# Half-width node one-hots and look-ups, and a second score column, in a graph-attention kernel with experts

## The chip, the cores and the metric

The kernel runs on one core of one Trainium2 chip. The metric is the device time of one execution in microseconds (us), lower is better. Below, TensorE, VectorE, ScalarE, GpSimd and SyncE are the core's five engines; in rows of the profile they are PE (its weight loads PEld), DVE, ACT, POOL and SP.

## The reference, cut to what matters

A graph-attention layer with 4 heads of 64 channels over 12500 nodes and 200000 edges sorted by destination, then a router and a two-of-six mixture of small experts. The part that the change touches is the attention:

```python
ft = (feat @ W).reshape(n, H, OUT)
e_src = sum(ft * w_att_src); e_dst = sum(ft * w_att_dst)
e = e_src[src] + e_dst[dst]
e = where(e >= 0, e, NEG_SLOPE * e)          # NEG_SLOPE = 0.2
ex = exp(e - emax[dst])                      # emax: largest e of a destination
a = ex / segment_sum(ex, dst)[dst] * dist
out = segment_sum(ft[src] * a, dst)
```

## The kernel before

The edges stand in 196 groups of 1024 (8 tiles of 128). The destinations stand in 98 blocks of 128 nodes. An item is a pair of a group and a block that meet: 293 of them, walked in order by a loop of 98 passes with 3 items each (`HI`). Destinations are dense at low numbers, so a block there has many groups; at the end there is about one group to a block, and most groups are cut by a block's border and give two items. Of such an item often only one half of the tiles (4 of 8) can hold edges of its block; a plan computed on the chip (`edge_tables`) marks that with a word `half` (0: all tiles, 1: the second half, 2: the first half).

One stage ahead, `features`, writes to DRAM a table with one row of 260 floats a node: 256 channels and 4 source scores. The main stage then runs five engines beside each other, tied by counting semaphores alone:

- GpSimd gathers the table rows of a group's 1024 edges, 8 indirect DMAs of 128 rows (line 971), into a ring of 4 slots. A slot is free when the items of the group four back have been multiplied: SyncE waits for that (line 959), starts the copy of the group's destinations to all partitions (line 931), and tells GpSimd. SyncE also announces a group whose rows and destinations have landed (lines 937 to 939).
- ScalarE compares a group's destinations with the block's node numbers (`onehot`, lines 1197 and 1200, two passes over 1024 elements): a one-hot of nodes by edges. It runs three items ahead.
- TensorE multiplies it with a table of 8 columns a node (`look_up`, line 1327): 8 tiles, each as three bf16 parts, 24 matmuls. The result holds for each edge its destination's score and the bound that stands in for emax. It runs two items ahead of the sums.
- VectorE, in `item`: adds the looked-up score to the gathered one (line 1016, for the next item), weighs by distance (line 1035), makes the leaky slope and subtracts the bound (lines 1021 and 1023, for the next item), multiplies the rows by the weights (line 1042; 8 tiles, or only the 4 that count), adds the last sums into SBUF (line 1058), and compares edges with nodes for the next item (`edge_onehot`, line 1005, two instructions of 4 tiles each, both always).
- ScalarE takes the exponential (lines 1205 and 1208).
- TensorE sums the weighted rows by destination (`sum_up`, line 1341; all tiles or only 4).

The order on TensorE is: look-ups of item k+2, then sums of item k. On VectorE, line 1016 for item k+1 waits for the look-ups of k+1 and comes ahead of the multiplication of item k in program order. Some blocks' finished sums are normalized between the items, and a router runs on them. A last stage runs the experts.

Of the kernel before, what the change touches and what calls it, by code (L numbers as in the profile page):

```python
# [8 lines left out]
ALU = mybir.AluOpType  # L9
# [16 lines left out]
ROW = D + HEADS  # L26
# [13 lines left out]
NODE_AT = LOOK_AT + 2 * NW  # L40
READY = NODE_AT + 2 * NW
# [271 lines left out]
def exact_bounds(nc, K, table, sched):  # L313
# [4 lines left out]
    with ExitStack() as ctx:  # L318
# [11 lines left out]
        def word(engine, reg, k, at, limit):  # L330

            engine.load([reg], sched[0:1, bass.ds(k * 2 + (NODE_AT + at), 1)])
            return engine.snap(reg, min_val=0, max_val=limit)
# [33 lines left out]
        def _(pe):  # L367
            far = pe.value_load(K.far_apart[0:1, 0:1], min_val=0, max_val=1)
            with pe.If(far > 0):
                with pe.Fori(0, NI) as k:  # L370
                    pe.wait_ge(gathered, 16 * GT * (k + 1))
                    for j in range(GT):
                        if j:
                            pe.wait_ge(maxed, k * GT + j)
                        for h in range(HEADS):
                            m = nc.tensor.transpose(ps[:, h * P:(h + 1) * P],
                                                    rows[:, j, D + h:D + h + 1].broadcast_to([P, P]), K.ident[:, :])
                        m.then_inc(spread, 1)
# [42 lines left out]
def edge_tables(nc, edges, K, sched):  # L421
# [3 lines left out]
    with ExitStack() as ctx:  # L425
# [5 lines left out]
        half = sb("half", [1, 320])  # L431
# [72 lines left out]
        def _(dve):  # L504
# [83 lines left out]
            column(SUMS_AT, 4, 3, half[:, 1:NW + 1])  # L588
            column(LOOK_AT, 2, 0, half[:, 1:NW + 1])
            column(LOOK_AT, 2, 1, flat[:, 3:NW + 3])  # L590
            column(NODE_AT, 2, 0, flat_g[:, 1:NW + 1])
            column(NODE_AT, 2, 1, flat[:, 1:NW + 1])
# [67 lines left out]
def constants(nc, K, W, att_src, att_dst):  # L660


    with ExitStack() as ctx:
# [30 lines left out]
        def _(dve):  # L694
# [10 lines left out]
            for c in range(2):  # L705
                st.did(nc.vector.tensor_reduce(K.wcat[:, c, D:D + 2 * HEADS],
                                               prod[:, c, :, :].rearrange("p i (h o) -> p (i h) o", h=HEADS),
                                               AX.X, ALU.add))


def features(nc, x, K, table):
# [3 lines left out]
    with ExitStack() as ctx:  # L715
# [82 lines left out]
        def _(act):  # L798
            def make_rows(q, h, it, more=True):
# [6 lines left out]
                for u in range(HB):  # L806
# [6 lines left out]
                    if u == 0 and it is not None:  # L813
# [4 lines left out]
                                         psF[k][:, D:D + 8], ACT.Copy).then_inc(scored, 1)  # L818
# [12 lines left out]
        def _(pe):  # L831
            def multiply(q, h, first=0):
# [11 lines left out]
                for u in range(HB):  # L844
# [8 lines left out]
                    for c in range(2):  # L853
                        m = nc.tensor.matmul(psF[k][:, 0:D + 8], xT[k][:, c * P:(c + 1) * P], K.wcat[:, c, :],
# [10 lines left out]
def main_stage(nc, K, table, x, sched, ydram, w, out):  # L865
# [3 lines left out]
    with ExitStack() as ctx:  # L869
# [13 lines left out]
        z = [sb(f"z{i}", [P, GT, HEADS]) for i in range(3)]  # L883
        msg = [sb(f"msg{i}", [P, GT, ROW]) for i in range(3)]
        sums = sb("sums", [P, AR, ROW])

# [26 lines left out]
        z_added, z_sloped = sem("z_added"), sem("z_sloped")  # L913
# [70 lines left out]
        def _(dve):  # L984
# [15 lines left out]
            def edge_onehot(q, h):  # L1000
# [3 lines left out]
                s = slice(h * HALF, (h + 1) * HALF)  # L1004
                v.scalar_tensor_tensor(  # L1005
                    by_edge[q][:, s, :],
                    K.dst_col[:, bass.ds(group, 1), s].rearrange("p a j -> p (a j)").unsqueeze(2).broadcast_to([P, HALF, P]),
                    less_base[:, bass.ds(block, 1)], K.row[:, :].unsqueeze(1).broadcast_to([P, HALF, P]),
                    ALU.add, ALU.is_equal).then_inc(edge_onehots, 1)

            def add_score(k, q):
# [4 lines left out]
                v.tensor_tensor(z[q][:, :, :], e_of(q)[:, :, 0:HEADS], rws[:, :, D:ROW], ALU.add).then_inc(z_added, 1)  # L1016

            def slope_score(k, q):
                zz = z[q][:, :, :]
                dve.wait_ge(z_added, k + 1)  # L1020
                v.scalar_tensor_tensor(zz, zz, SLOPE, zz, ALU.mult, ALU.max).then_inc(z_sloped, 1)
                dve.wait_ge(z_sloped, k + 1)
                v.tensor_tensor(zz, zz, e_of(q)[:, :, HEADS:8], ALU.subtract).then_inc(scored, 1)  # L1023

            def item(k, i):
# [9 lines left out]
                v.tensor_tensor(wd[i], msg[i][:, :, D:ROW], flat(K.dist_col[:, bass.ds(group, 1), :])  # L1035
                                .unsqueeze(2).broadcast_to([P, GT, HEADS]), ALU.mult).then_inc(wd_made, 1)
                slope_score(k + 1, after)
                half = dve.snap(words[i][3], min_val=0, max_val=2)
                for case, tiles in ((0, slice(0, GT)), (1, slice(HALF, GT)), (2, slice(0, HALF))):
                    with dve.If(half == case):  # L1040
                        dve.wait_ge(wd_made, k + 1)
                        v.tensor_tensor(  # L1042
                            msg[i][:, tiles, 0:D].rearrange("p j (h n) -> p j h n", h=HEADS),
                            rws[:, tiles, 0:D].rearrange("p j (h n) -> p j h n", h=HEADS),
                            wd[i][:, tiles, :].unsqueeze(3).broadcast_to([P, tiles.stop - tiles.start, HEADS, OUT]),
                            ALU.mult).then_inc(weighted, 1)
# [3 lines left out]
                edge_onehot(after, 0)  # L1050
                edge_onehot(after, 1)

            def add_sums(k, before, q):
# [4 lines left out]
                v.tensor_tensor(to, to, psA[q][:, 0:ROW], ALU.add).then_inc(added, 1)  # L1058
# [3 lines left out]
            def take_sums(pair, adds):  # L1062
# [4 lines left out]
                st.did(v.tensor_scalar(den[:, :, :], both[:, :, D:ROW], TINY, None, ALU.max))  # L1067
# [12 lines left out]
                st.did(v.tensor_copy(both, none[:, :].unsqueeze(2).broadcast_to([P, 2, ROW])))  # L1080
# [37 lines left out]
            rest, look = look_rest[:, :, :], K.look[:, :, :]  # L1118
            for n in range(3):
                part = look_parts[:, :, 8 * n:8 * n + 8]  # L1120
                st.did(v.tensor_copy(part, look if n == 0 else rest))
                st.settle()
                if n < 2:
                    st.did(v.tensor_tensor(rest, look if n == 0 else rest, part, ALU.subtract))
# [9 lines left out]
            edge_onehot(0, 0)  # L1134
            edge_onehot(0, 1)
# [33 lines left out]
        def _(act):  # L1169
            a = nc.scalar  # L1170
            words = [[act.alloc_register(f"act_word{q}{i}") for i in range(2)] for q in range(3)]
# [3 lines left out]
            def fetch(q, k):  # L1175
                act.load(words[q], plan[0:1, bass.ds(k * 2 + NODE_AT, 2)])

# [8 lines left out]
            def onehot(k, i, early=False):  # L1186
# [8 lines left out]
                else:  # L1195
                    act.wait_ge(group_ready, g + 1)
                a.activation(apart[i][:, :], drow[:, bass.ds(g % RING, 1), :].rearrange("p a n -> p (a n)"), ACT.Abs,  # L1197
                             bias=K.nid[:, bass.ds(b, 1)], scale=-1.0).then_inc(apart_made, 1)
                act.wait_ge(apart_made, k + 1)
                a.activation(by_node[i][:, :], apart[i][:, :], ACT.Relu, bias=one[:, 0:1], scale=-1.0)\  # L1200
                 .then_inc(node_onehots, 1)

            def exp_item(k, i):
                act.wait_ge(scored, k + 1)
                a.activation(z[i][:, :, :], z[i][:, :, :], ACT.Relu, scale=-1.0).then_inc(z_kept, 1)  # L1205
                act.wait_ge(z_kept, k + 1)
                act.wait_ge(summed, k + 1)
                a.activation(msg[i][:, :, D:ROW], z[i][:, :, :], ACT.Exp, scale=-1.0).then_inc(exped, 1)
# [104 lines left out]
        def _(pe):  # L1313
            t = nc.tensor
            words = [[pe.alloc_register(f"pe_word{q}{i}") for i in range(2)] for q in range(3)]
# [3 lines left out]
            def fetch(q, k):  # L1319
                pe.load(words[q], plan[0:1, bass.ds(k * 2 + LOOK_AT, 2)])  # L1320

            def look_up(k, i, b):

                pe.wait_ge(node_onehots, k + 1)
                for j in range(GT):
                    for n in range(3):
                        m = t.matmul(psE[i][:, 8 * j:8 * j + 8], by_node[i][:, j * P:(j + 1) * P],  # L1327
                                     look_parts[:, bass.ds(b, 1), 8 * n:8 * n + 8].rearrange("p a n -> p (a n)"),
                                     start=(n == 0), stop=(n == 2))
                m.then_inc(looked_up, 1)  # L1330

            def sum_up(k, i, half):


                for case, tiles in ((0, range(GT)), (1, range(GT // 2, GT)), (2, range(GT // 2))):
                    with pe.If(half == case):
                        pe.wait_ge(edge_onehots, 2 * k + 2)
# [578 lines left out]
```

## Time and profile before

| what | us |
|---|---|
| median of three runs | 4143.24 |
| lowest and highest run | 4138.2 to 4157.55 |
| the profiled execution | 4150.22 |
| its span, first to last instruction | 4148.4 |
| TensorE busy over the span | 2566.3 |
| VectorE busy | 1914.2 |
| ScalarE busy | 1508.1 |
| GpSimd busy | 2137.7 |

The profile is of one execution. Busy times of an engine add up its instructions; register, branch and semaphore instructions are not counted. "Idle before" is the time that the engine stood idle ahead of a group of instructions, with what ended it; "issue" means that nothing in the profile ended it, "remote" an event whose author the profile does not find, "SPq" SyncE's own queue. In a timeline each row has its start, its length, the engine, the line of code, the operation, what it writes and reads, and how many instructions are merged.

### The profile page before, as it was taken

The numbers are of one execution on the slowest core, as the hardware profiler recorded it, in microseconds if no ns is written. First come the engines' busy times: TensorE is split into PE (matmuls) and PEld (weight loads), VectorE is DVE, ScalarE is ACT, GpSimd is POOL, SyncE is SP. The second block draws the span as 40 slices with busy tenths as digits, with TensorE's granted clock in tenths as the row PEclk, the third lists the DMA queues.
The fourth block names the chain that finished last, engine by engine and source line by source line (L and its number), as shares of the span: only waits on it lengthen the run. The fifth ranks groups of instructions, "written<-read, shape, count | busy, mean of one in ns | idle before, by whom it ended". The sixth has DMA issues, their size and how long they took to land. (4 is left out here: it accounts for less than half of the span.)

```text
span 4148.4 us, 63209 instructions
## 1 busy us (share of the span) xinstructions
PE 2566.3 (62%) x15568; PEld 2013.7 (49%) x15569; DVE 1914.2 (46%) x4409; ACT 1508.1 (36%) x2731; POOL 2137.7 (52%) x2064
## 2 busy tenths in 40 slices
PE   2744455555565555555555556566666668999995
PEld 1633243443344343444444445444555457777774
DVE  4533333443444444444555556555656683333322
ACT  0631222222232332333333334344434444544442
POOL 0025555555554555445454454544444246777775
PEclk9976667767677677677767777677777879999998
DMA  3543434433343443334333343433343243454453
GB/s 102 160 125 116 118 112 118 120 116 115 116 129 108 119 121 108 107 105 121 114 118 106 111 126 114 118 115 115 118 119 120 72 62 68 80 81 79 81 81 52
DMA packets 231754, 444.52 MB, mean 107 GB/s; under 512 B 55832, under 2 KB 148796, under 8 KB 230783
## 3 DMA queue, kind: packets, MB, share of 16 engines
q0 software_dynamic: 114816, 262.31, 26.0%
q1 hardware_dynamic: 76924, 142.34, 11.1%
q10 hardware_dynamic: 39924, 38.86, 2.9%
q8 instruction: 33, 0.54, 0.1%
q14 instruction: 57, 0.47, 0.0%
HBM read 375.94 MB, written 68.81 MB: 107 GB/s over the span
## 5 line engine op out<-in xcount | busy, mean ns | idle before, releaser
L971 POOL DMA_INDIRECT m_rows<-table,src_col x1568 | 1547.9, 987 | 1664.3 <-SPq L959 962.5
L1341 PE MATMUL m_A<-m_msg,m_by_edge 128*128 128x260 f32 x3920 | 1322.7, 498 | 535.4 <-issue 304.6
L1341 PEld LDWEIGHTS m_A<-m_msg,m_by_edge 128*128 128x128 f32 x3920 | 961.9, 253 | 805.8 <-issue 580.5
L1327 PE MATMUL m_E<-m_look_parts,m_by_node 128*128 x7104 | 300.5, 167 | 652.3 <-issue 635.2
L1016 DVE TENSOR_TENSOR m_z<-m_E,m_rows 128x32 f32<-128x32 f32 x295 | 56.2, 190 | 1335.7 <-remote 1191.8
L1327 PEld LDWEIGHTS m_E<-m_look_parts,m_by_node 128*128 128x128 bf16 x7104 | 264.6, 99 | 764.2 <-issue 729.8
L1042 DVE TENSOR_TENSOR m_msg<-m_rows,m_A 128x2048 f32<-128x2048 f32 (+1 forms) x294 | 568.1, 1932 | 114.4 <-issue 114.4
L1205 ACT ACTIVATE m_z<-m_z 128x32 f32<-128x32 f32 x295 | 67.5, 229 | 1063.0 <-DVE m_z L1023 791.9
L1197 ACT ACTIVATE m_apart<-m_drow,nid 128x1024 bf16 x297 | 341.1, 1148 | 291.6 <-issue 159.2
L1005 DVE SCALAR_TENSOR_TENSOR m_by_edge<-dst_col,m_less_base,row 128x512 f32<-128x512 f32 x590 | 416.7, 748 | 2.8 <-issue 2.7
L1547 POOL DMA_INDIRECT out<-x_con,x_to_i x206 | 329.2, 1598 | 107.8 <-issue 76.1
L1200 ACT ACTIVATE m_by_node<-m_apart,m_one 128x1024 bf16<-128x1024 bf16 x297 | 341.0, 1148 | 10.0
L1714 DVE TENSOR_TENSOR x_con<-x_X,x_b 128x512 f32<-128x512 f32 x103 | 71.3, 692 | 389.3 <-DMA out<-x_con,x_to_i 354.5
L1538 POOL DMA_INDIRECT x_yr<-ydram,x_from_i x206 | 205.4, 997 | 66.0 <-issue 61.9
L1828 PE MATMUL x_H<-x_yT,x_c 128*128 128x256 f32 x824 | 201.2, 387 | 12.6 <-issue 9.8
L1839 PE MATMUL x_X<-x_c,x_h 128*128 128x256 f32 x824 | 196.1, 381 | 3.8 <-DVEq L1721 3.0
L1828 PE MATMUL x_G<-x_h,x_c 128*128 128x256 f32 x824 | 196.3, 381 | 3.0 <-issue 3.0
L1773 ACT ACTIVATE x_h<-x_H,x_b 128x256 f32<-128x256 f32 x206 | 86.4, 470 | 299.1 <-PE x_H L1828 282.6
L1763 ACT ACTIVATE x_c<-x_w 128x512 f32 x309 | 182.7, 627 | 6.1 <-DVEq L1695 5.1
L1828 PEld LDWEIGHTS x_H<-x_yT,x_c 128*128 128x128 f32 x824 | 148.9, 191 | 43.9 <-issue 27.1
L1839 PEld LDWEIGHTS x_X<-x_c,x_h 128*128 128x128 f32 x824 | 157.1, 191 | 26.3 <-issue 4.9
L1828 PEld LDWEIGHTS x_G<-x_h,x_c 128*128 128x128 f32 x824 | 157.4, 191 | 24.9 <-issue 3.3
(244 smaller groups left out, 2309.4 us busy)
## 6 DMA issues: line engine op xcount, KB each, us to landing
m_drow<-edges SPq DMA_DIRECT2D x196, 512.0 KB
m_rows<-table,src_col POOLq DMA_INDIRECT x1568
ydram<-m_y ACTq DMA_DIRECT2D x49, 264.0 KB
table<-f_rowbuf SPq DMA_DIRECT2D x14, 910.0 KB, 5.4
m_xb<-in_x ACTq DMA_DIRECT2D x48, 256.0 KB
out<-m_x ACTq DMA_DIRECT2D x48, 256.0 KB
f_xin<-in_x SPq DMA_DIRECT2D x13, 896.0 KB, 6.6
x_w<-in_L_ffn_expert_w SPq DMA_DIRECT2D x18, 256.0 KB, 5.7
```

What stands on the lines that cost most here:

```text
L971: nc.gpsimd.indirect_dma_start(rows[:, g % RING, j, :], None, table, bass.IndirectOffsetOnAxis(ap=K.src_col[:, g, j:j + 1], axis=0)).then_ ...
L1005: v.scalar_tensor_tensor(by_edge[q][:, s, :], K.dst_col[:, bass.ds(group, 1), s].rearrange("p a j -> p (a j)").unsqueeze(2).broadcast_to([ ...
L1042: v.tensor_tensor(msg[i][:, tiles, 0:D].rearrange("p j (h n) -> p j h n", h=HEADS), rws[:, tiles, 0:D].rearrange("p j (h n) -> p j h n", h ...
L1197: a.activation(apart[i][:, :], drow[:, bass.ds(g % RING, 1), :].rearrange("p a n -> p (a n)"), ACT.Abs, bias=K.nid[:, bass.ds(b, 1)], scal ...
L1200: a.activation(by_node[i][:, :], apart[i][:, :], ACT.Relu, bias=one[:, 0:1], scale=-1.0)\
L1327: m = t.matmul(psE[i][:, 8 * j:8 * j + 8], by_node[i][:, j * P:(j + 1) * P], look_parts[:, bass.ds(b, 1), 8 * n:8 * n + 8].rearrange("p a ...
L1341: m = t.matmul(psA[i][:, 0:ROW], by_edge[i][:, j, :], msg[i][:, j, :], start=(j == tiles[0]), stop=(j == tiles[-1]))
L1538: g.indirect_dma_start(yr[t % YR][:, i, :], None, ydram, bass.IndirectOffsetOnAxis(ap=from_i[:, 2 * t + i:2 * t + i + 1], axis=0))\
L1547: g.indirect_dma_start(out, bass.IndirectOffsetOnAxis(ap=to_i[:, 2 * t + i:2 * t + i + 1], axis=0), con[t % CR][:, i, :], None, bounds_che ...
L1763: a.activation(into[t % 2][:, :, :].rearrange("p c n -> p (c n)"), of[:, bass.ds(expert(t), 1), :, :].rearrange("p e c n -> p (e c n)"), A ...
L1828: i = t_.matmul(ps[t % 2][:, m * TILE:(m + 1) * TILE], weight[t % 2][:, c, m * P:(m + 1) * P], of[t % 2][:, c, :], start=(c == 0), stop=(c ...
L1839: m = t_.matmul(psX[t % 2][:, i * D:(i + 1) * D], h2[t % 2][:, c, i * P:(i + 1) * P], c3[t % 2][:, c, :], start=(c == 0), stop=(c == 1))
```

## The change

- Each table row has 264 floats: 256 channels, 4 source scores times the slope, and 4 source scores. The looked-up columns are likewise the slope times the destination score less the bound, and the score less the bound. One addition of 8 columns gives both branches of the leaky slope, and one maximum picks the larger: the old pair of slope and subtraction (lines 1021 and 1023) becomes one instruction.
- The plan has one more word in the parts for TensorE's look-ups and ScalarE, and another code for the half: `only` is 8 (all tiles), 4 (tiles 4 to 7) or 0 (tiles 0 to 3), so it serves as an offset as well.
- VectorE's edge comparison is one instruction, of 8 tiles or of the 4 that count. The multiplication has two cases in place of three.
- ScalarE's node comparison (both passes) and TensorE's look-ups take only the 4 tiles that count. The other tiles of the look-ups' result keep what an earlier item left there; nothing uses it.

The diff, cut to its core:

```diff
-ROW = D + HEADS
+ROW = D + 2 * HEADS
+MSG = D + HEADS
+NF = D + 3 * HEADS
...
+            st.did(v.tensor_scalar(only[:, :], half[:, :], -float(GT // 2), float(GT), ALU.mult, ALU.add))
...
-            def edge_onehot(q, h):
+            def edge_onehot(q):
...
+                with dve.If(only == GT):
+                    compare(slice(0, GT), GT)
+                with dve.Else():
+                    compare(bass.ds(dve.snap(words[q][3], min_val=0, max_val=HALF), HALF), HALF)
...
-                v.tensor_tensor(z[q][:, :, :], e_of(q)[:, :, 0:HEADS], rws[:, :, D:ROW], ALU.add).then_inc(z_added, 1)
+                v.tensor_tensor(z[q][:, :, :], e_of(q), rws[:, :, D:ROW], ALU.add).then_inc(z_added, 1)
 
             def slope_score(k, q):
-                zz = z[q][:, :, :]
                 dve.wait_ge(z_added, k + 1)
-                v.scalar_tensor_tensor(zz, zz, SLOPE, zz, ALU.mult, ALU.max).then_inc(z_sloped, 1)
-                dve.wait_ge(z_sloped, k + 1)
-                v.tensor_tensor(zz, zz, e_of(q)[:, :, HEADS:8], ALU.subtract).then_inc(scored, 1)
+                v.tensor_tensor(z[q][:, :, 0:HEADS], z[q][:, :, 0:HEADS], z[q][:, :, HEADS:2 * HEADS], ALU.max)\
+                 .then_inc(scored, 1)
...
-                half = dve.snap(words[i][3], min_val=0, max_val=2)
-                for case, tiles in ((0, slice(0, GT)), (1, slice(HALF, GT)), (2, slice(0, HALF))):
-                    with dve.If(half == case):
+                with dve.If(only == GT):
+                    multiply(slice(0, GT), GT)
+                with dve.Else():
+                    multiply(bass.ds(dve.snap(words[i][3], min_val=0, max_val=HALF), HALF), HALF)
...
+                    with act.If(act.snap(words[i][2], min_val=0, max_val=GT) == GT):
+                        compare(slice(0, GE))
+                    with act.Else():
+                        compare(bass.ds(act.snap(words[i][2], min_val=0, max_val=GT // 2) * P, GE // 2))
...
+                    for case, tiles in ((GT, range(GT)), (GT // 2, range(GT // 2, GT)), (0, range(GT // 2))):
+                        with pe.If(only == case):
+                            products(tiles)
```

## Rows read from the trace of the kernel before

**Rows 1.** Waits: engine, line, what ended the wait: total us, times, longest.
```profile
DVE m_z L1016 <- remote: 1191.8, 126, 18.2
POOL m_rows L971 <- SPq L959: 962.5, 125, 15.5
ACT m_z L1205 <- DVE m_z L1023: 791.9, 171, 19.2
...
PE m_E L1327 <- issue: 635.2, 503, 8.4
```

**Rows 2.** Waits of SyncE's queue alone, same columns.
```profile
SPq L959 <- DVE m_msg L1042: 1961.5, 141, 22.6
```

**Rows 3.** Timeline, 1103 to 1112 us, an early stretch, four of its rows.
```profile
1103.67 0.95 POOL L971 DMA_INDIRECT m_rows<-table,src_col  x1 [0.30 <-issue]
...
1107.51 0.46 PE L1327 MATMUL m_E<-m_look_parts,m_by_node 128*128 x12 [1.23 <-issue]
...
1107.72 0.19 DVE L1016 TENSOR_TENSOR m_z<-m_E,m_rows 128x32 f32<-128x32 f32 x1 [17.18 <-remote]
...
1111.78 1.01 POOL L971 DMA_INDIRECT m_rows<-table,src_col  x1 [7.16 <-SPq L959]
```

**Rows 4.** Timeline, 2917 to 2928 us, a late stretch, five of its rows.
```profile
2917.63 2.29 DVE L1042 TENSOR_TENSOR m_msg<-m_rows,m_A 128x2048 f32<-128x2048 f32 x1 [0.23 <-issue]
...
2920.02 5.35 PE L1341 MATMUL m_A<-m_msg,m_by_edge 128*128 128x260 f32 x16 [3.06 <-DVE m_msg L1042]
...
2920.17 1.41 DVE L1005 SCALAR_TENSOR_TENSOR m_by_edge<-dst_col,m_less_base,row 128x512 f32<-128x512 f32 x2
...
2920.73 1.02 POOL L971 DMA_INDIRECT m_rows<-table,src_col  x1 [6.24 <-SPq L959]
...
2927.14 1.22 DVE L1042 TENSOR_TENSOR m_msg<-m_rows,m_A 128x1024 f32<-128x1024 f32 x1 [0.90 <-issue]
```

**Rows 5.** Groups by line and shape, whole span: count | busy us, mean ns | idle before.
```profile
L971 POOL DMA_INDIRECT m_rows<-table,src_col x1568 | 1547.9, 987 | 1664.3 <-SPq L959 962.5 <-issue 701.9
...
L1042 DVE TENSOR_TENSOR m_msg<-m_rows,m_A 128x2048 f32<-128x2048 f32 x196 | 448.4, 2288 | 42.5 <-issue 42.5
L1005 DVE SCALAR_TENSOR_TENSOR m_by_edge<-dst_col,m_less_base,row 128x512 f32<-128x512 f32 x590 | 416.7, 748 | 2.8 <-issue 2.7
...
L1327 PE MATMUL m_E<-m_look_parts,m_by_node 128*128 x7104 | 300.5, 167 | 652.3 <-issue 635.2 <-ACT m_by_node L1200 16.0
...
L1058 DVE TENSOR_TENSOR m_sums<-m_sums,m_A 128x260 f32 x296 | 124.0, 419 | 5.6 <-issue 3.7 <-PE m_A L1341 1.9
L1042 DVE TENSOR_TENSOR m_msg<-m_rows,m_A 128x1024 f32<-128x1024 f32 x98 | 119.7, 1221 | 71.9 <-issue 71.9
...
L1035 DVE TENSOR_TENSOR m_A<-m_msg,dist_col 128x32 f32<-128x32 f32 x294 | 58.5, 199 | 11.8
L1016 DVE TENSOR_TENSOR m_z<-m_E,m_rows 128x32 f32<-128x32 f32 x295 | 56.2, 190 | 1335.7 <-remote 1191.8 <-issue 124.6 <-PE m_E L1327 18.9
L1023 DVE TENSOR_TENSOR m_z<-m_z,m_E 128x32 f32<-128x32 f32 x295 | 55.2, 187 | 10.2
L1021 DVE SCALAR_TENSOR_TENSOR m_z<-m_z 128x32 f32<-128x32 f32 x295 | 55.0, 186 | 0.0
```

**Rows 6.** Line 971 by stretches: stretch, length, busy (count), TensorE clock, DMA share, GB/s.
```profile
500.00:900.00 400.00, 224.89 (x230) 0.69 0.40 117
...
2800.00:3200.00 400.00, 193.38 (x194) 0.77 0.39 117
```

**Rows 7.** Line 1042 by the same stretches.
```profile
500.00:900.00 400.00, 70.85 (x33) 0.69 0.40 117
...
2800.00:3200.00 400.00, 84.05 (x47) 0.77 0.39 117
```

**Rows 8.** DMA queues of the whole span: packets, MB, share of 16 engines' time.
```profile
q8 instruction: 33, 0.54, 0.1%
q14 instruction: 57, 0.47, 0.0%
```

More of the change, by code:

```diff
@@ L430, in edge_tables @@
         in_second, in_first = sb("in_second", [P, 1]), sb("in_first", [P, 1])
-        half = sb("half", [1, 320])
+        half, only = sb("half", [1, 320]), sb("only", [1, 320])
         ones = sb("ones", [P, 1])
@@ L882, in main_stage @@
         one = sb("one", [P, 1])
-        z = [sb(f"z{i}", [P, GT, HEADS]) for i in range(3)]
-        msg = [sb(f"msg{i}", [P, GT, ROW]) for i in range(3)]
-        sums = sb("sums", [P, AR, ROW])
+        z = [sb(f"z{i}", [P, GT, 2 * HEADS]) for i in range(3)]
+        msg = [sb(f"msg{i}", [P, GT, MSG]) for i in range(3)]
+        sums = sb("sums", [P, AR, MSG])
         r1, rb = sb("r1", [P, 2, RH]), sb("rb", [P, 1])
@@ L1049, in item @@
                 add_sums(k, before, after)
[L1050 to L1051 removed]
+                edge_onehot(after)
             def add_sums(k, before, q):
@@ L1117, in _ @@
             st = Steps(dve, look_steps)
-            rest, look = look_rest[:, :, :], K.look[:, :, :]
+            rest = look_rest[:, :, :]
+            ends, bound = K.look[:, :, 0:HEADS], K.look[:, :, HEADS:2 * HEADS]
+            st.did(v.scalar_tensor_tensor(rest[:, :, 0:HEADS], ends, SLOPE, bound, ALU.mult, ALU.subtract))
+            st.did(v.tensor_tensor(rest[:, :, HEADS:2 * HEADS], ends, bound, ALU.subtract))
+            st.settle()
             for n in range(3):
                 part = look_parts[:, :, 8 * n:8 * n + 8]
-                st.did(v.tensor_copy(part, look if n == 0 else rest))
+                st.did(v.tensor_copy(part, rest))
                 st.settle()
                 if n < 2:
-                    st.did(v.tensor_tensor(rest, look if n == 0 else rest, part, ALU.subtract))
+                    st.did(v.tensor_tensor(rest, rest, part, ALU.subtract))
                     st.settle()
@@ L1170, in _ @@
             a = nc.scalar
-            words = [[act.alloc_register(f"act_word{q}{i}") for i in range(2)] for q in range(3)]
+            words = [[act.alloc_register(f"act_word{q}{i}") for i in range(3)] for q in range(3)]
             done, routed, ready_pairs, due_pairs, group_of, due_now = [
@@ L1314, in _ @@
             t = nc.tensor
-            words = [[pe.alloc_register(f"pe_word{q}{i}") for i in range(2)] for q in range(3)]
+            words = [[pe.alloc_register(f"pe_word{q}{i}") for i in range(3)] for q in range(3)]
             done, routed, ready_pairs, due_pairs, due_now = [
@@ L1319, in fetch, with look_up, products @@
             def fetch(q, k):
[L1320 to L1330, printed above, removed]
+                pe.load(words[q], plan[0:1, bass.ds(k * 3 + LOOK_AT, 3)])
+            def look_up(k, i, b, only=None):
+                def products(tiles):
+                    pe.wait_ge(node_onehots, k + 1)
+                    for j in tiles:
+                        for n in range(3):
+                            m = t.matmul(psE[i][:, 8 * j:8 * j + 8], by_node[i][:, j * P:(j + 1) * P],
+                                         look_parts[:, bass.ds(b, 1), 8 * n:8 * n + 8].rearrange("p a n -> p (a n)"),
+                                         start=(n == 0), stop=(n == 2))
+                    m.then_inc(looked_up, 1)
+                if only is None:
+                    products(range(GT))
+                else:
+                    for case, tiles in ((GT, range(GT)), (GT // 2, range(GT // 2, GT)), (0, range(GT // 2))):
+                        with pe.If(only == case):
+                            products(tiles)
             def sum_up(k, i, half):
```

104 lines of the change are left out of this document (58 added, 46 removed).

## The prediction, made before the changed kernel ran

> **What bounds the kernel now.** I read the waits first, because no engine is busy all the time. The span's largest wait on VectorE is ahead of line 1016: 1191.8 us in 126 waits; on GpSimd it is the wait for a free slot: 962.5 us in 125 waits [rows 1]. The reader is to see that these two belong together. A slot is opened by the multiplication of line 1042, for which SyncE's queue waited 1961.5 us [rows 2], and line 1016 stands ahead of that multiplication in VectorE's order. GpSimd's own pace doesn't change here: 1568 gathers at 0.987 us [rows 5] and 0.30 us between two [rows 3] are 2018 us, and with the 962.5 us for slots 2980 us. So the gathers set the length of the main stage, and what a change there can win is part of the 962.5 us.
>
> Then the timeline, for what line 1016 waits for. Early, the last gather of a run is issued at 1103.67; TensorE's look-ups, which had come one by one with gaps of a microsecond and more, come in one burst at 1107.51, and line 1016 starts 0.2 us later, after 17.18 us; the next gather starts 4 us after that [rows 3]. In all TensorE stood 635.2 us ahead of line 1327 in 503 pauses of 1.26 us on average, and no semaphore ended them [rows 1]. So the look-ups crawl while gathers land, and the loop is: gathers, crawl until they have landed, look-ups, lines 1016 to 1042, slot, gathers. In the late stretch a full item's multiplication takes 2.29 us and the slot wait is 6.24 us [rows 4].
>
> Last, what a half item costs on the clock. Between 500 and 900 us there are 230 gathers, 28.75 groups, and 33 multiplications in 70.85 us; at 2.288 and 1.221 us that makes 4.4 half ones. Between 2800 and 3200 us there are 194 gathers, 24.25 groups, and 47 multiplications in 84.05 us: 22.0 half ones [rows 5 to 7]. The two equations, 28.75 g + 4.4 h = 400 and 24.25 g + 22.0 h = 400, give 13.4 us for a group with a full item and 3.4 us for each half item more (with a block's normalization in it). There are 98 half items [rows 5], so some 335 us hang on them.
>
> **The change, part by part.** The sum is made against the profiled execution, 4150.2 us, 7 us over the median.
>
> Full items, 196. Lines 1021 and 1023 (0.186 and 0.187 us) become one of 0.187; the addition of line 1016 doubles its width. VectorE's two multiplications give (2.288 - 1.221) / 1024 = 1.04 ns an element, so 32 more are 0.03 us: 0.16 us less ahead of each multiplication [rows 5]. The two edge comparisons took 1.41 us together [rows 4]; one of 1024 elements is 0.748 + 512 x 1.04 ns = 1.28 us by the same slope: 0.13 us less, but behind the multiplication, where it counts only if the next item is ready. If only items on which a slot hangs count: 125 x 0.16 = 20 us. If all counts: 196 x 0.29 = 57 us. I take 30, near the lower end, since VectorE has 1191.8 us of waits that swallow the rest.
>
> Half items, 98. Again 0.16 us. The edge comparison goes from 1.41 to 0.748 us: 0.66. The idle time ahead of a half multiplication is 71.9 / 98 = 0.73 us against 42.5 / 196 = 0.22 for a full one [rows 5], so two skipped cases at most cost 0.51 us, 0.26 each; with two cases in place of three I take 0.48 us there, 0.25 less. Together 1.07 us of VectorE's 4.54 us for such an item (lines 1016, 1035, 1021, 1023, 1042, 1058 and 1005 sum to 3.81, and the 0.73 of idle). The item costs 3.4 us on the clock, three quarters of VectorE's time for it, so I let three quarters through: 0.80 x 98 = 79 us. Bounds: 0, if VectorE then only waits longer for the look-ups, and 105.
>
> Look-ups. 98 x 12 of the 7104 matmuls go, 16.6%. If TensorE's pauses ahead of line 1327 shrink in proportion, 105 us. What ends the crawl is the landing of the gathers and not the look-ups' end, which speaks for 0. Half items stand mostly in the late stretch, where the crawl is shorter. I take a third, 35 us.
>
> ScalarE's comparisons. Two passes of 98 items are halved, but ScalarE itself waits 791.9 us for VectorE at line 1205 [rows 1], and it compares three items ahead. I cost this at nothing; the cover is that wait, and ScalarE's new branch is under it as well.
>
> Branches. Each item gets a case distinction on VectorE ahead of the edge comparison, one on ScalarE, and three on TensorE ahead of and behind the look-ups. The price is the 0.26 us above. TensorE's sequencer goes through them while the engine is still in a sum (5.35 us for a full one [rows 4]); VectorE's goes through its one while the engine multiplies. Queued behind TensorE's cases are the look-ups that line 1016 waits for. I take one exposed skip for each half item, 98 x 0.26 = 25 us lost; bounds 0, and three for each of 294 items, 229 us.
>
> Small things. Some six short VectorE instructions more ahead of the loop, at 0.186 to 0.419 us [rows 5]: 2 us lost. Table rows grow from 1040 to 1056 bytes, 1.5%. The DMA engines are busy for 0.39 to 0.40 of the time [rows 6] and GpSimd's issue does not depend on the row's length, so 0; if landing grew in step, 1.5% of 1547.9 us, 23 us lost.
>
> Sum: -30 - 79 - 35 + 25 + 2 = -117 us. From 4150.2 that is 4033, from the median **4026 us**. With the ends of each term that help, -267, and with those that hurt, +260; I don't expect them together, and the forecast's own range is 3960 to 4120.
>
> **The rivals.**
>
> (a) The landing decides. If line 1016 is always released when the gathers have landed, shorter work on VectorE and TensorE only makes longer waits. Left are the 20 us of the shortened score and the 27 us of branches and set-up: 4143 + 7 = 4150 us, no change. For it: the early rows [rows 3]. Against: a half item costs 3.4 us now, which it would not if the landing hid it.
>
> (b) Late like early. A group costs 400 / 24.25 = 16.5 us late and 400 / 28.75 = 13.9 us early, although gathers take equally long; early, two groups are often gathered back to back. If the late look-ups, with 24 instructions less in half items, get through before the crawl begins, a slot opens while GpSimd is still at work, and the late half of the groups, 98, gains up to 2.6 us each: 255 us more, 3771 us; with half of that, 3900.
>
> (c) Branches on the path, slower. If TensorE's sequencer isn't ahead, because it stood at the wait for the multiplication just before, then all three cases lie between sum and look-ups, and each item pays 0.78 us: +229 - 30 - 79 + 2 = +122, 4265 us. It decides once more than about 1.5 skips an item are exposed. For it: the half multiplication shows its 0.51 us openly [rows 5]. Against: two thirds of the sums are full, with 5.35 us of cover where TensorE runs slowly [rows 4].
>
> (d) Code that is not at hand, slower. TensorE's loop body grows by 48 look-up matmuls an item, most of them jumped over. If each jump had to fetch code, and that took one of today's pauses of 1.26 us, 294 items would pay 370 us: 4143 - 117 + 370 = 4396 us. Against it: the sums' three cases are jumped over in the same way now, for 294 items, and the whole span has 33 + 57 = 90 packets of instructions [rows 8], too few for one per item.
> The Trainium skill, "Runtime: NRT & Kernel Launch", section "Instruction fetch mechanics", says that a taken branch to a place outside the pages held makes the engine wait for a DMA fetch; by that rule this change, which is made of branches, would lose as in (d), and the packets of this trace do not show such fetches in the loop.
>
> That the change does not do what it says is hardly possible in one respect: the marks that it extends are the ones that already give 98 half multiplications [rows 5].
>
> **How the numbers follow.** Forecast 0.59, (a) 0.16, (b) 0.12, (c) 0.10, (d) 0.03. About 0.5% of the time, 21 us, can be told from no change here. Faster by more is the forecast and (b), 0.71; within it (a), 0.16; slower (c) and (d), 0.13. The range 3900 to 4150 holds the forecast, (a) and the nearer half of (b), about 0.8.
>
> **What would show it.** In the changed profile line 1327 has about 5930 matmuls; if the waits ahead of it fall from 635.2 us by less than 35, the third term is wrong. The slot wait of line 971 falls from 962.5 to about 845; if it stays while VectorE's busy time falls, (a) holds. The edge comparison shows 98 instructions near 0.75 us and 196 near 1.28. Idle time ahead of the half comparison or of the half look-ups with "issue" shows (c); more instruction packets show (d). If the late stretch has more than 26 groups in 400 us, (b) is at work. The prediction is wrong above all if the crawl of the look-ups depends on something other than how many of them there are.

## The result, and the profile after

The changed kernel took 4072.37 us in the median (4057.51 to 4089.46), the kernel before 4151.27 beside it: a ratio of 0.9807, 95% interval 0.9781 to 0.9833, 79 us less. The forecast was 117 us less. The profiled execution took 4067.63 us, its span 4065.9.

Waits of the kernel after, in the columns of [rows 1]; the last row is SyncE's queue [rows 2]:

```profile
DVE m_z L1031 <- remote: 1131.0, 122, 26.3
POOL m_rows L979 <- SPq L967: 812.3, 122, 15.9
...
ACT m_z L1235 <- DVE m_z L1035: 677.9, 114, 24.3
...
PE m_E L1358 <- issue: 476.5, 374, 6.3
...
SPq L967 <- DVE m_msg L1055: 1858.2, 151, 21.2
```

Groups by line and shape of the kernel after, in the columns of [rows 5]. Line 979 is the gather, 1055 the multiplication, 1015 the edge comparison, 1358 the look-ups, 1031 and 1035 the addition and the maximum of the scores:

```profile
L979 POOL DMA_INDIRECT m_rows<-table,src_col x1568 | 1609.5, 1026 | 1515.5 <-SPq L967 812.3 <-issue 702.9 <-remote 0.3
...
L1055 DVE TENSOR_TENSOR m_msg<-m_rows,m_A 128x2048 f32<-128x2048 f32 x196 | 448.5, 2288 | 37.4 <-issue 35.6
L1358 PE MATMUL m_E<-m_look_parts,m_by_node 128*128 x5928 | 256.7, 167 | 542.5 <-issue 476.5 <-ACT m_by_node L1222 65.3
L1015 DVE SCALAR_TENSOR_TENSOR m_by_edge<-dst_col,m_less_base,row 128x1024 f32<-128x1024 f32 x197 | 252.3, 1281 | 19.6 <-issue 19.5
...
L1055 DVE TENSOR_TENSOR m_msg<-m_rows,m_A x98 | 119.7, 1221 | 105.8 <-issue 105.8
L1015 DVE SCALAR_TENSOR_TENSOR m_by_edge<-dst_col,m_less_base,row 128x512 f32 x98 | 73.4, 749 | 3.3 <-issue 3.1
...
L1031 DVE TENSOR_TENSOR m_z<-m_E,m_rows 128x64 f32<-128x64 f32 x295 | 66.1, 224 | 1337.5 <-remote 1131.0 <-issue 105.5 <-PE m_E L1358 99.8
...
L1035 DVE TENSOR_TENSOR m_z<-m_z 128x32 f32<-128x32 f32 x295 | 55.2, 187 | 0.1
```

Line 979 in the late stretch of [rows 6], and the instruction queues of [rows 8], both of the kernel after:

```profile
2800.00:3200.00 400.00, 198.08 (x192) 0.77 0.41 120
```

```profile
q8 instruction: 33, 0.54, 0.1%
q14 instruction: 58, 0.48, 0.0%
```

The slot wait fell from 962.5 to 812.3 us, 150 us, and that is where the gain is. But it is not all kept: the gathers themselves grew from 1547.9 to 1609.5 us, 62 us, which the prediction had ruled out. That leaves 88 us, close to the 82.5 us by which the two spans differ. The timeline of the kernel after (start, length, engine, line) shows where the longer gathers come from:

```profile
1000.04 1.28 DVE L1015 SCALAR_TENSOR_TENSOR m_by_edge<-dst_col,m_less_base,row 128x1024 f32<-128x1024 f32 x1
...
1000.60 1.55 POOL L979 DMA_INDIRECT m_rows<-table,src_col  x1 [0.30 <-issue]
...
1006.25 2.29 DVE L1055 TENSOR_TENSOR m_msg<-m_rows,m_A 128x2048 f32<-128x2048 f32 x1 [0.17 <-issue]
...
1007.49 0.96 POOL L979 DMA_INDIRECT m_rows<-table,src_col  x1 [0.30 <-issue]
```

The gather that starts inside the 1.28 us comparison takes 1.55 us and ends 0.83 us after the comparison's end; one that starts inside the multiplication, which lasts longer, takes its usual 0.96. Before the change the gather inside the two shorter comparisons took 1.02 us [rows 4]. The same holds for all 1568 gathers of the kernel after: the 168 that start inside a full comparison take 1.50 us on average, the 242 that start inside a multiplication and the 885 that start beside no VectorE instruction 0.955. The Trainium skill, "SBUF — State Buffer", section "Who interferes with whom", says that a VectorE instruction with two inputs in SBUF contends with a GpSimd instruction that reads SBUF, and that one with at most one such input, outside the two-port modes, does not. The trace agrees: the comparison reads destinations and numbers, both in SBUF; the multiplication reads its weights from PSUM (`m_A`). The gathers do take longer for it, 62 us in all. That the kernel as a whole loses by a longer comparison does not follow: the runs below say otherwise.

### The profile page after: what moved, and what is told of

It reads as the page before. It is cut to its first block and busy times, and to the rows that moved or that the text cites. A ratio compares the mean times of both kernels' runs of the same rounds, so it can differ in the third digit from the quotient of the medians.

```text
span 4065.9 us, 62336 instructions
## 1 busy us (share of the span) xinstructions
PE 2524.4 (62%) x14394; PEld 1989.4 (49%) x14395; DVE 1788.7 (44%) x3825; ACT 1426.9 (35%) x2731; POOL 2199.7 (54%) x2064
## 5 line engine op out<-in xcount | busy, mean ns | idle before, releaser
L979 POOL DMA_INDIRECT m_rows<-table,src_col x1568 | 1609.5, 1026 | 1515.5 <-SPq L967 812.3
L1379 PEld LDWEIGHTS m_A<-m_msg,m_by_edge 128*128 128x128 f32 x3920 | 976.0, 256 | 804.3 <-issue 593.0
L1031 DVE TENSOR_TENSOR m_z<-m_E,m_rows 128x64 f32<-128x64 f32 x295 | 66.1, 224 | 1337.5 <-remote 1131.0
L1358 PE MATMUL m_E<-m_look_parts,m_by_node 128*128 x5928 | 256.7, 167 | 542.5 <-issue 476.5
L1358 PEld LDWEIGHTS m_E<-m_look_parts,m_by_node 128*128 128x128 bf16 x5928 | 227.2, 99 | 623.6 <-issue 586.0
L1219 ACT ACTIVATE m_apart<-m_drow,nid 128x1024 bf16 (+1 forms) x297 | 299.2, 1008 | 434.2 <-issue 319.2
L1015 DVE SCALAR_TENSOR_TENSOR m_by_edge<-dst_col,m_less_base,row 128x1024 f32<-128x1024 f32 (+1 forms) x295 | 325.7, 1104 | 22.9 <-issue 22.6
L1222 ACT ACTIVATE m_by_node<-m_apart,m_one 128x1024 bf16<-128x1024 bf16 (+1 forms) x297 | 299.2, 1007 | 19.5 <-issue 2.2
```

Of the source, the lines that this page charges most:

```text
L979: nc.gpsimd.indirect_dma_start(rows[:, g % RING, j, :], None, table, bass.IndirectOffsetOnAxis(ap=K.src_col[:, g, j:j + 1], axis=0)).then_ ...
L1015: v.scalar_tensor_tensor(by_edge[q][:, tiles, :], K.dst_col[:, bass.ds(group, 1), tiles].rearrange("p a j -> p (a j)").unsqueeze(2).broadc ...
L1219: a.activation(apart[i][:, edges], drow[:, bass.ds(g % RING, 1), edges].rearrange("p a n -> p (a n)"), ACT.Abs, bias=K.nid[:, bass.ds(b, 1 ...
L1222: a.activation(by_node[i][:, edges], apart[i][:, edges], ACT.Relu, bias=one[:, 0:1], scale=-1.0)\
L1379: m = t.matmul(psA[i][:, 0:MSG], by_edge[i][:, j, :], msg[i][:, j, :], start=(j == tiles[0]), stop=(j == tiles[-1]))
```

## The experiments

All ratios are to the kernel before, run beside each. That kernel itself took 4143 us beside the first four runs and 4080 to 4088 beside the others, so runs of different sessions are compared by their ratios, and with room for some 0.7% (the account of e8 to e10 below says why). Sessions: e1 to e4; e8 to e11; f1 to f3; g1.

| run | ratio [interval] | median us | gathers us | VectorE busy us |
|---|---|---|---|---|
| after | 0.9807 [0.9781, 0.9833] | 4072.37 | 1609.5 | 1788.7 |
| e1_split | 0.9987 [0.9973, 1.0001] | 4132.81 | 1529.0 | 1813.4 |
| e2_all_nodes | 0.9814 [0.9791, 0.9838] | 4060.79 | 1598.8 | 1788.8 |
| e3_act_all | 0.9819 [0.9788, 0.985] | 4063.89 | 1602.0 | 1788.6 |
| e4_cases_all | 0.9942 [0.9921, 0.9962] | 4112.93 | 1604.1 | 1789.7 |
| e8_split_late | 1.0055 [1.0033, 1.0077] | 4104.8 | 1534.2 | 1812.4 |
| e9_before_late | 1.0072 [1.0046, 1.0098] | 4107.68 | 1549.5 | 1913.7 |
| e10_nodes_late | 0.9885 [0.9859, 0.9911] | 4035.85 | 1602.3 | 1787.2 |
| e11_one_seven | 0.9903 [0.9879, 0.9926] | 4044.36 | 1612.9 | 1809.9 |
| f1_split_spread_first | 1.0052 [1.0027, 1.0077] | 4103.2 | 1550.6 | 1811.7 |
| f2_before_spread_first | 0.9988 [0.9965, 1.0012] | 4079.09 | 1558.1 | 1915.4 |
| f3_before_one_compare | 0.9671 [0.9635, 0.9706] | 3949.93 | 1647.4 | 1876.8 |
| g1_after_full_compare | 0.9675 [0.9651, 0.9699] | 3959.91 | 1642.2 | 1832.5 |

### One part of the change undone at a time

**e1_split**: the full comparison as two instructions of four tiles again, everything else as after the change.

```diff
                 with dve.If(only == GT):
-                    compare(slice(0, GT), GT)
+                    for t in range(0, GT, 4):
+                        c = compare(slice(t, t + 4), 4)
+                    c.then_inc(edge_onehots, 1)
```

> The changed kernel, with the full edge comparison again as two instructions of 4 tiles (half items keep one). Theory: GpSimd's first gather of a group starts while VectorE is in the edge comparison and has to wait for its end; two short instructions leave a gap, one long one does not. The first gather then falls from 1.27 us on average to about 1.02, GpSimd's gathers from 1609 to about 1550 us, and the time from 0.981 of the kernel before to 0.968 to 0.975, although VectorE spends 196 x 0.13 = 26 us more. Rival: the longer gather is hidden by what the loop waits for anyway; then the ratio stays at 0.981 or rises to 0.987 with VectorE's 26 us.

Measured 0.9987, the whole gain gone; both expectations fall. The gathers are fast again, as expected, but the slots come late. A wait and two groups of e1_split:

```profile
POOL m_rows L979 <- SPq L967: 947.8, 142, 15.6
```

```profile
L979 POOL DMA_INDIRECT m_rows<-table,src_col x1568 | 1529.0, 975 | 1651.5 <-SPq L967 947.8 <-issue 703.1 <-remote 0.6
...
L1015 DVE SCALAR_TENSOR_TENSOR m_by_edge<-dst_col,m_less_base,row 128x512 f32<-128x512 f32 x394 | 277.8, 747 | 2.3 <-issue 2.3
```

VectorE works only 25 us more than after the change (1813.4 against 1788.7), and the time is 69 us longer than e3_act_all's in the same session (e3 has the change's own ratio, see below). So everything else in the change, taken together, brings nothing that can be measured. The rows of 264 floats don't slow the gathers either: 0.975 us here, 0.987 with 260.

**e2_all_nodes**: look-ups and node comparisons of all 8 tiles for every item, without TensorE's and ScalarE's cases. **e3_act_all**: only ScalarE's comparison of all. **e4_cases_all**: TensorE's three cases stay, each with all 8 tiles.

```diff
 e2:
-look_up(k + 2, (i + 2) % 3, pe.snap(words[i][1], min_val=0, max_val=NB), pe.snap(words[i][2], min_val=0, max_val=GT))
+look_up(k + 2, (i + 2) % 3, pe.snap(words[i][1], min_val=0, max_val=NB))
 e2 and e3:
...
-                    with act.If(act.snap(words[i][2], min_val=0, max_val=GT) == GT):
-                        compare(slice(0, GE))
-                    with act.Else():
-                        compare(bass.ds(act.snap(words[i][2], min_val=0, max_val=GT // 2) * P, GE // 2))
+                compare(slice(0, GE))
 e4:
-                    for case, tiles in ((GT, range(GT)), (GT // 2, range(GT // 2, GT)), (0, range(GT // 2))):
+                    for case in (GT, GT // 2, 0):
                         with pe.If(only == case):
-                            products(tiles)
+                            products(range(GT))
```

> The changed kernel without its half look-ups and half node comparisons: TensorE again 24 look-up matmuls for every item without cases, ScalarE again both passes over 1024. What is left is the second score column and the half edge comparison. By the prediction's terms (look-ups 35 us, branches 25 us lost) little changes: ratio to the kernel before 0.983. If the look-ups carry the gain (rival, 80 to 105 us), it goes back to 1.00 or above; if landing decides everything, it stays at 0.981.

> The changed kernel with ScalarE comparing all 1024 edges of each item again; TensorE's look-ups stay half. Theory: ScalarE's comparison lies under its waits, ratio 0.981 as the changed kernel. Rival: the 2 x 0.43 us of a half item lie ahead of the look-ups on the path, 98 x 0.85 = 83 us slower, ratio 1.00.

> The changed kernel, but each of TensorE's three cases does all 8 tiles, so that the branches and the longer code stay and no matmul is saved. Against the run without cases and with whole look-ups this gives the price of the branches: 25 us by the prediction, so a ratio about 0.006 above that run's; if the branches are covered, the same ratio; if they lie on the path, 150 us and a ratio 0.036 above it. Against the changed kernel it gives what 24 look-up matmuls less in a half item are worth.

e2 has 0.9814 and e3 0.9819, both the change's own ratio, as expected: the half node comparisons on ScalarE are worth nothing, and the half look-ups nothing net. e4 shows why, with twice the price of branches that was expected. Its branches without fewer matmuls cost 4112.93 - 4060.79 = 52 us against e2, 0.18 us for each of 294 items; the 1176 matmuls saved give back 4112.93 - 4063.89 = 49 us against e3. Both differences stand within one session. (e4 keeps ScalarE's half comparisons, which e2 and e3 lack; by e3 they count for nothing.) The wait ahead of e4's look-ups:

```profile
PE m_E L1358 <- issue: 468.7, 372, 5.1
```

### Is it VectorE's time, the delay of the gathers, or the length of the comparison?

The next thought was that a held-back first gather leaves TensorE more time before the gathers slow it. e8, e9 and e10 were to delay the gathers by themselves; in e11 VectorE has the same count and time as in e1, with one long instruction.

```diff
 e8 (on e1_split), e9 (on before), e10 (on e2_all_nodes):
                     pool.wait_ge(slot_free, g - RING + 1)
+                    for _ in range(12):
+                        pool.wait_ge(gathered[g % RING], 16 * GT * (g // RING))
 e11 (on e1_split):
-                    for t in range(0, GT, 4):
-                        c = compare(slice(t, t + 4), 4)
+                    for t, n in ((0, 1), (1, GT - 1)):
+                        c = compare(slice(t, t + n), n)
```

> e1_split (the full edge comparison as two instructions of four tiles, ratio 0.9987) with twelve waits on a semaphore that has long come, on GpSimd ahead of each group's first gather, which hold the gathers back by about 0.6 us (an estimate) and touch nothing on VectorE. Theory that the one long comparison helps because it holds GpSimd's first gather back (1.27 us in the mean after the change, 1.00 in e1_split), so that TensorE gets more of its products through before the gathers slow it: the ratio goes back to 0.978 to 0.986, and the wait for a free slot on SyncE's queue falls from 947.8 us to below 860. Rival, that the gain of the one comparison is VectorE's own 0.22 us less per full item (196 of them, 43 us): the ratio stays at 0.998 to 1.012, the delay being lost or hidden.

> The kernel before with the same twelve waits ahead of each group's first gather and no other change. Theory of the held-back gather: faster, 0.980 to 0.992, though nothing is computed less. Rival: 1.000 to 1.015, since 0.6 us for each of 125 groups is 75 us on the gathers' path.

> e2_all_nodes (the kernel after without the half look-ups and half node comparisons, ratio 0.9814) with the same twelve waits ahead of each group's first gather. Theory of the held-back gather: the long comparison has only part of the delay that helps, so the same or better, 0.968 to 0.982. Rival: 0.982 to 0.996.

> As e1_split, but the full edge comparison is one instruction of one tile and then one of seven, so VectorE has as many instructions as in e1_split and about the same time (some 1.5 us for a full item), while one long instruction (about 1.1 us) is left. Theory of the held-back gather: first gathers of a group near 1.2 us again and a ratio of 0.979 to 0.988. Rival, VectorE's time and count: 0.996 to 1.001 as in e1_split.

The delay failed as a treatment: from the end of a multiplication to the gather that it released it is 0.80 us in all three, and 0.81 without the waits. So they test nothing about a delay; that all three ratios lie in the ranges of their rivals says nothing either. Their ratios stand 0.7% above those of e1 (1.0055 for 0.9987), before (1.0072) and e2 (0.9885 for 0.9814). e9 and the kernel before ran in one session, 26 us apart, which speaks for a cost of the waits in a place where the trace does not show it. f1, below, has no such waits and stands as far above e1, which speaks for a kernel before that stood better in the later sessions. Which it is stays open; it is the room left above.

e11 is the telling one. The groups of e8_split_late, where the twelve waits stand between SyncE's signal and the gather, so that the wait for a slot counts as "issue":

```profile
L979 POOL DMA_INDIRECT m_rows<-table,src_col x1568 | 1534.2, 978 | 1634.1 <-issue 1631.0 <-SPq L967 3.0
...
L1017 DVE SCALAR_TENSOR_TENSOR m_by_edge<-dst_col,m_less_base,row 128x512 f32<-128x512 f32 x394 | 277.8, 746 | 7.6 <-issue 7.6
```

and those of e11_one_seven:

```profile
L979 POOL DMA_INDIRECT m_rows<-table,src_col x1568 | 1612.9, 1029 | 1486.4 <-SPq L967 782.2 <-issue 703.9 <-remote 0.3
...
L1015 DVE SCALAR_TENSOR_TENSOR m_by_edge<-dst_col,m_less_base,row 128x896 f32<-128x896 f32 x197 | 225.9, 1146 | 2.5 <-issue 2.5
...
L1015 DVE SCALAR_TENSOR_TENSOR m_by_edge<-dst_col,m_less_base,row 128x128 f32<-128x128 f32 x197 | 68.3, 347 | 7.0 <-issue 6.9
```

Within one session, with as many instructions on VectorE and the same busy time (1809.9 against 1812.4 us), the split 1 + 7 is 60 us faster than 4 + 4, although its gathers take 79 us more. e8 has the twelve waits and e11 has not; if they cost what e9 stands above the kernel before, 26 us, then 34 us are left. The ratios of e11 and e1, neither of which has them, differ by 0.0084, 34 us too, and their intervals lie apart. The ratio of e11, 0.9903, falls between the two expected ranges, so VectorE's time may have a part in the gain. But with that time equal, a long instruction is faster than two halves, by 34 to 60 us: its length counts.

### A real delay, and one comparison alone

**f1** and **f2** raise the slot's signal behind the issue of the destinations' copy; **f3** is the kernel before with its two comparisons of every item made one.

```diff
 f1 (on e1_split), f2 (on before):
-                    sp.sem_inc(slot_free, 1)
                     spread(at, i)
+                    sp.sem_inc(slot_free, 1)
 f3 (on before):
-                s = slice(h * HALF, (h + 1) * HALF)
+                s = slice(0, GT)
...
-                edge_onehot(after, 0)
-                edge_onehot(after, 1)
+                edge_onehot(after)
...
-                        pe.wait_ge(edge_onehots, 2 * k + 2)
+                        pe.wait_ge(edge_onehots, k + 1)
```

> e1_split (the full edge comparison as two instructions of four tiles, ratio 0.9987) with one thing moved: SyncE issues the copy of the next destinations first and raises slot_free for GpSimd behind it. The issue of that copy takes 0.26 to 0.33 us on SyncE's queue with some 0.1 us of register work, so the first gather of a group that waited for its slot starts about 0.4 us later (seen as 1.2 us in place of 0.81 from the end of the multiplication to the gather). The twelve waits of e8 to e10 moved that start by nothing (0.80 for 0.81 us), so this is the first real delay. Theory that one long comparison helps because it holds the first gather back: the ratio returns to 0.978 to 0.988, with over 10 stretches of three groups' gathers back to back. Rival, that holding the gathers back costs what it takes and the gain has another source: 0.998 to 1.012.

> The kernel before with the same move alone (copy of the destinations issued ahead of slot_free, so gathers that waited start about 0.4 us later). Theory of the held-back gather: 0.980 to 0.992. Rival: 1.000 to 1.014 (0.4 us for some 128 starts is 51 us on the gathers' path).

> The kernel before with one part of the change alone: the two 4-tile edge comparisons of every item are one instruction of eight tiles (1.28 us for 1.49 us), nothing halved, no column of scores, the slope as before. VectorE has 294 instructions and 62 us less. Theory that the long comparison carries the gain: 0.978 to 0.988, the whole of the change or nearly, with first gathers of a group near 1.27 us. Rival, that it takes the half comparisons or the pair of scores as well: 0.990 to 1.000.

This time the gathers did start later: 1.34 us behind the multiplication, in f1 and f2 alike, where it had been 0.81. Two rows of the timeline of f1_split_spread_first, from the multiplication's end at 1003.28 to the gather:

```profile
1000.99 2.29 DVE L1057 TENSOR_TENSOR m_msg<-m_rows,m_A 128x2048 f32<-128x2048 f32 x1 [0.16 <-issue]
...
1004.62 1.14 POOL L979 DMA_INDIRECT m_rows<-table,src_col  x1 [3.07 <-SPq L968]
```

The delay brought nothing: 1.0052 on the split kernel, where 0.978 to 0.988 was expected, and 0.9988 on the kernel before, where 0.980 to 0.992 was. Runs of three or more groups gathered back to back number 7 in f1, where over 10 were expected. The theory of the delayed start falls too.

f3 is the surprise: 0.9671, 130 us less than before from that one edit, more than the whole change brings, and below the range of either expectation. Its wait and groups, ahead of them those of f2, of the same session:

```profile
POOL m_rows L971 <- SPq L960: 874.6, 132, 16.3
...
L971 POOL DMA_INDIRECT m_rows<-table,src_col x1568 | 1558.1, 994 | 1575.7 <-SPq L960 874.6 <-issue 697.8 <-remote 3.3
```

```profile
POOL m_rows L971 <- SPq L959: 668.4, 113, 15.1
```

```profile
L971 POOL DMA_INDIRECT m_rows<-table,src_col x1568 | 1647.4, 1051 | 1373.7 <-issue 704.9 <-SPq L959 668.4 <-remote 0.3
...
L1005 DVE SCALAR_TENSOR_TENSOR m_by_edge<-dst_col,m_less_base,row 128x1024 f32<-128x1024 f32 x295 | 377.5, 1280 | 0.4 <-issue 0.3
```

Against f2 the gathers take 89 us more and the slots are waited for 206 us less. (Against the trace of the kernel before, of the first session, it is 100 us more and 294 us less.) VectorE is busy for 88 us longer than in the kernel after.

**g1_after_full_compare** turns it round: the kernel after, with the half comparison taken out.

```diff
-                with dve.If(only == GT):
-                    compare(slice(0, GT), GT)
-                with dve.Else():
-                    compare(bass.ds(dve.snap(words[q][3], min_val=0, max_val=HALF), HALF), HALF)
+                compare(slice(0, GT), GT)
```

> The kernel after with one edit: the edge comparison is one instruction of eight tiles for every item, for the half items too (1.28 us in place of 0.75 in 98 of them, so VectorE works 52 us more). Theory that the length of the comparison brings the gain and the half comparisons give part of it back: the ratio falls from 0.981 to 0.958 to 0.973, with over 18 stretches of three or more groups' gathers back to back. Rival, that VectorE's time is what counts and the other parts of the change keep it from showing: 0.983 to 0.995, slower than the kernel after.

```profile
POOL m_rows L979 <- SPq L967: 680.9, 111, 16.8
```

```profile
L979 POOL DMA_INDIRECT m_rows<-table,src_col x1568 | 1642.2, 1047 | 1383.8 <-issue 701.9 <-SPq L967 680.9 <-remote 0.6
...
L1015 DVE SCALAR_TENSOR_TENSOR m_by_edge<-dst_col,m_less_base,row 128x1024 f32<-128x1024 f32 x295 | 377.0, 1278 | 2.6 <-issue 2.0 <-remote 0.5
```

0.9675, in the range of the theory, with 20 runs of three or more groups, where over 18 were expected and the kernel after has 14: the half comparison, meant to save VectorE 0.53 us in 98 items, costs 0.9807 - 0.9675 = 0.0132, about 54 us, more than the 0.7% of room. (By the medians alone, which are of two sessions, it would be 112.) VectorE is busy for 44 us more and the kernel is faster. The edit takes out the branch ahead of the comparison as well; VectorE's idle time there falls from 22.9 to 2.6 us, which is less than the gain, but a run with the branch and a full comparison in both cases was not made. And g1 equals f3: beyond one long comparison for every item, the rest of the change, taken together, has no measurable effect. Both beat the kernel before and the kernel after; f3 does it with one edit.

**What stays open** is how a longer comparison helps. Counted over all 1568 gathers, the time beyond 0.955 us each, that is the time for which they were held, is 35 us in e1, 38 in e8, 52 in before, 114 in after, 116 in e11, 148 in g1 and 151 in f3. In f1 and f2, which started later, it is 54 and 62. So there are three steps: 35 to 62 us held at ratios of 0.9987 to 1.0072, some 105 to 116 at 0.9807 to 0.9942, and 148 to 151 at 0.967. But for e4, whose branches cost 52 us, the step goes with the time, within the room; that the hold causes the gain is not shown, and a hold inside a group's gathers without a long comparison was not tried.

Nor is it shown whom the hold would help. A guess is that TensorE gets more done before the gathers slow it. Counted between 6 and 10 us after the first gather of a run of two or more groups, TensorE ends 29 matmuls and weight loads in before, 30 in e1, 33 in f1 and 30 in f2, and 37 in after, 38 in e11, 42 in f3. But in g1 it is 37.5, no more than in after, though g1 is faster. And from the first gather of group 4 to that of group 195, f3 takes 111 us less than f2, of which 79 fall on the second half of the groups; there 50 of f2's 74 runs are a single group, which this count leaves out. TensorE's granted clock, a mean over times at 1.2 and at 2.4 GHz, is 0.73 of full speed over these groups in f2 and 0.74 in f3, and TensorE's busy time for as many matmuls 1653.7 and 1608.7 us: the clock can be a part of the gain, or follow from it.

## Why the prediction was right, and where it was wrong

The direction and the range held: 4072 lies in 3960 to 4120. The place was right as well: the slot wait, said to fall to 845 us, is 812.3, and the count of matmuls is 5928. But that the sum came near is luck: its largest term, the half items, was wrong, and the one long comparison, which paid, stood at less than half its worth.

**Half items, -79 us: wrong.** This is the main step that failed. The prediction let three quarters of 1.07 us of VectorE's time through for each half item, 0.66 us of it from the halved edge comparison. e1_split keeps all of that and brings 0.0013 in all. Against one long comparison, halving it, with its branch, is a loss of about 54 us (g1). VectorE's time for such an item was not on the path as the two equations on groups and half items had made it seem; what those gave was a price per item, not who sets it. The idle time ahead of a half multiplication, expected to fall by 0.25 us, rose from 71.9 to 105.8 us, 0.35 us each [rows 5].

**Full items, -30 us: right in sign, less than half in size.** The one comparison of 196 items is worth 69 us (e1 against e3). Its 1.28 us was forecast to the hundredth, but the term counted VectorE's time, and e11 shows that half or more of the gain comes without it.

**GpSimd's own pace: wrong.** "GpSimd's own pace doesn't change here" misses 62 us. The width of the rows is indeed free, as costed; the comparison's length is not.

**Look-ups, -35, and branches, +25: both too small, and they cancel.** Measured: 49 and 52 us. The wait ahead of the look-ups fell from 635.2 to 476.5 us, far more than the 35 that was the mark, and still it was no gain: e4, with all matmuls and the branches, has 468.7 there. The mark that the prediction set for this term could not tell.

**ScalarE, 0: right** (e3). Six short instructions, 2 us: not tried.

**The rivals.** (a) does not hold for the change as a whole, yet for nearly all of its parts taken together: shorter work on VectorE and TensorE brought nothing net (e1). (b) did not come by its mark: the late stretch has 192 gathers in 400 us, 24.0 groups, where it had 24.25 [rows 6] and over 26 was the mark. That window lies further along in the edges in the faster kernel, though, and tells little. Counted by groups, from the first gather of group 98 to that of group 195 it is 1496 us for 1571, 75 us less, and 18 less from group 4 to group 98: the gain lies where (b) put it, at a third of its 255 us. Not in its way: the gathers of the second half still come in 71 separate runs, where they came in 75. (c) is half there: TensorE's branches cost 52 us, not 229, and the comparison's branch shows 3.3 us of idle time in 98. (d) did not come: 33 and 58 instruction packets for 33 and 57 [rows 8]. The rule of the Trainium skill that the prediction weighed there ("Runtime: NRT & Kernel Launch", "Instruction fetch mechanics") has no effect that these packets show; what the branches' 52 us consist of is not shown.

One of the prediction's sums is off: the ends that hurt (20 us kept for full items, 229 for branches, 2 and 23 for small things) make +234 us, not +260. The forecast doesn't rest on it.

## What to carry to other kernels

When engines wait for each other in a ring, a price per item on the clock does not say whose time it is: undo one part at a time, and keep VectorE's busy time equal while changing the shape of its work, before crediting a saved microsecond. An instruction that halves the work can cost more than it saves; here one instruction over all 8 tiles, half of them unused in 98 items, without the branch, is some 54 us better than the shorter one. And a delay that is meant as a test must be seen in the trace before its time is read.

## What the runs showed of the hardware that was not expected

- A gather's issue on GpSimd takes 1.50 us on average when it starts inside a comparison of 1.28 us, whose two inputs are in SBUF, and 0.955 inside a multiplication of 2.29 us with one input in PSUM. A held one ends 0.83 us after the comparison.
- Twelve waits on a semaphore that has long come moved GpSimd's next gather by nothing (0.80 us for 0.81); moving a signal behind one DMA issue on SyncE moved it by 0.53 us (1.34 for 0.81).
- Three cases on TensorE, two of them jumped over, cost 0.18 us an item (e4 against e2).
- The same kernel before took 4143 us in one session and 4080 in a later one on the same chip, each time within 0.6%.
